# Second normalisation, gates and expert choice of most row tiles inside the last attention head

## The edit

- In the last head, tiles 0 to 5 get their statistics, normalisation and split between the score tiles, in two batches of three; 1/sqrt comes from a power on POOL and one Newton step on DVE. Tiles 6 and 7, 8 and 9, and 10 follow as batches with a square root on ACT.
- ACT makes the scaled rows and their high halves straight from acc with a scale and a bias; DVE subtracts. Tiles 0 to 5 are transposed by DMA, the others on TensorE.
- Gates of tiles 0 to 2 run before the attention product of tile 9, those of 3 to 9 after the product of tile 10, tile 10 last. Choice and rank are done for tiles 0 to 9, then for tile 10.
- The slot arithmetic takes block and row from the rank with a rounding constant, and adds the expert's base afterwards. The multiplication of `block_id` goes from POOL to DVE.
- Row stores to DRAM go to POOL's queue, tile by tile, and expert 3's load waits for them; expert 4 waits for two gathers, experts 5 to 7 are loaded in quarters, each after the last has landed.
- The transposes of x for blocks 2 on are issued by ACT.
- In head 0 each `mask_part` comes one place later, the first one after the projections of q, k and v.
- Buffers are laid out anew for this.

```diff
+            def row_turn(t):
+
+                sp.wait_ge(s["ynsp_lo"], t + 1)
+                sp.dma_start_transpose(ynT[:, t, :, :, :].rearrange("p s f n -> p (s f) n"),
+                                       ynsp[:, t, :, :].rearrange("p s d -> p (s d)")).then_inc(y_turned[t // 3], 16)
+
             sp.wait_ge(s["proj_done"], GROUPS * h + 12)
-            expert_in(0)
             for t in range(T):
                 turn(h, t)
+                if t == 0:
+                    sp.wait_ge(s["logits_done"], T * h + 1)
+                    expert_in(0)
                 if t == 2:
...
-            expert_in(2)
...
-            for a, b in ((0, 5), (5, T)):
-                sp.wait_ge(s["ynsp_lo"], b)
-                sp.dma_start(yn_rows[a * P:b * P, :].rearrange("(t p) d -> p t d", p=P), yn_tiles[:, a:b, :]).then_inc(s["yn_stored"], 16)
-            sp.dma_start(yn_rows[NP:N + P, :], yn_tiles[0:N + P - NP, 0, :]).then_inc(s["yn_stored"], 16)
-            sp.wait_ge(s["acc_done"], T * H + 1)
-            sp.dma_start(b2bc, b2.partition_broadcast(P)).then_inc(s["b2_loaded"], 16)
+                    sp.dma_start(b2bc, b2.partition_broadcast(P)).then_inc(s["b2_loaded"], 16)
+                if t == 6:
+                    row_turn(0)
+                if t == 7:
+                    row_turn(1)
+                    row_turn(2)
+            for k in range(3, EARLY):
+                row_turn(k)
+            sp.wait_ge(s["logits_done"], T * H)
+            for e in range(1, 3):
+                expert_in(e)
+            sp.wait_ge(s["yn_out"], 16 * (T + 1))
+            expert_in(3)
             experts_in(range(3))
-            for e in range(3, 5):
-                expert_in(e)
             sp.wait_ge(s["base_ready"], T)
             for rows, view in token_rows(out, acc[:, :, :]):
                 sp.dma_start(rows, view).then_inc(s["base_stored"], 16)
-            def x_turn(j):
-
-                sp.wait_ge(x_in[j % XR], 16 * (j // XR + 1))
-                sp.wait_ge(s["ex_h"], 2 * (j - 1))
-                sp.dma_start_transpose(xT[:, j % 2, :, :, :].rearrange("p s f n -> p (s f) n"), xb[:, j % XR, :]).then_inc(x_turned[j % 2], 16)
-
-            experts_in((3,))
-            expert_in(5)
-            experts_in((4,))
-            x_turn(2)
-            expert_in(6)
-            x_turn(3)
-            expert_in(7)
-            experts_in((5,))
-            x_turn(4)
-            experts_in((6,))
-            x_turn(5)
-            experts_in((7,))
-            for j in range(6, BLOCKS):
-                x_turn(j)
+            for j in range(2):
+                sp.wait_ge(x_in[j], 16)
+            expert_in(4)
+            sp.wait_ge(s["av_done"], T * H)
+            experts_in((3, 4))
+            for e in range(5, E):
+                for k in range(4):
+                    sp.dma_start(we[:, e, 2048 * k:2048 * (k + 1)], w_split[e * P:(e + 1) * P, k, :]).then_inc(expert_loaded[e], 16)
+                    sp.wait_ge(expert_loaded[e], 16 * (k + 1))
+                sp.sem_inc(s["experts_ready"], 1)
             sp.wait_ge(s["mixed"], 16 * BLOCKS)
 
 
...
-            pool.wait_ge(s["route_consts"], 7)
+            pool.wait_ge(s["route_consts"], 8)
             gp.tensor_tensor(ids[:, 0:T], ids[:, 0:T], rowok[:, :, 0], ALU.mult).then_inc(s["route_consts"], 1)
 
-            for k in range(2):
-                pool.wait_ge(s["block_hot_ready"], k + 1)
-                gp.tensor_tensor(block_id[:, k, :, :], block_hot[:, k, :, :],
-                                 ids[:, 0:T].unsqueeze(2).to_broadcast([P, T, BLOCKS]), ALU.mult).then_inc(s["block_id_ready"], 1)
+            for n, (a, b) in enumerate(((0, 3), (3, EARLY))):
+                pool.wait_ge(s["var2_done"], n + 1)
+                gp.tensor_tensor(rstd[:, a:b], std[:, a:b], minus_half[:, 0:b - a], ALU.pow).then_inc(s["guess2_done"], 1)
+            pool.wait_ge(s["turned_lo"], 16 * T * H)
+            for t in range(T):
+                pool.wait_ge(s["ynsp_lo"], t + 1)
+                rows = ynsp[:, t, :, :].rearrange("p s d -> p (s d)")
...
+            def batch_of(t):
+
+                return 1 + [a <= t < b for a, b in BATCHES].index(True)
+
+            def row_scaled(t):
+
+                act.wait_ge(s["rbias_ready"], batch_of(t))
+                if t >= 2:
+                    act.wait_ge(s["ynsp_lo"], t - 1)
+                A.activation(yn[:, t % 2, :], acc[:, t, :], ACT.Identity, bias=col(rbias, t), scale=col(rstd, t)).then_inc(s["yn_early"], 1)
+
+            def row_hi(t):
+
+                act.wait_ge(s["rbias_ready"], batch_of(t))
+                A.activation(ynsp[:, t, 0, :], acc[:, t, :], ACT.Identity, bias=col(rbias, t), scale=col(rstd, t)).then_inc(s["ynsp_hi"], 1)
+
+            def row_base(t):
+
+                act.wait_ge(s["base_scale_ready"], batch_of(t))
+                act.wait_ge(s["base_bias_ready"], batch_of(t))
+                if t < T - 1:
+                    act.wait_ge(s["yn_early"], t + 1)
+                else:
+                    act.wait_ge(s["yn_late"], 1)
+                act.wait_ge(s["ynsp_hi"], t + 1)
+                A.activation(acc[:, t, :], acc[:, t, :], ACT.Identity, bias=col(base_bias, t), scale=col(base_scale, t)).then_inc(s["base_ready"], 1)
+
+            def row_T_out(t):
+
+                act.wait_ge(s["ynT_done"], t - EARLY + 1)
+                if t >= 8:
+                    act.wait_ge(s["gates_done"], t - 7)
...
+                row_hi(t)
+            for t in range(3, EARLY):
+                row_base(t)
+            root(4, 8, 10)
+            for t in range(8, 10):
+                row_scaled(t)
+                row_hi(t)
+            root(5, 10, 11)
+            row_T_out(6)
+            row_T_out(7)
+            row_hi(10)
+            for t in range(8, T):
+                row_T_out(t)
+            row_base(6)
+            for t in range(7, T):
+                row_base(t)
             A.activation(act_dummy[:, 1:2], zero[:], ACT.Exp)
             act.wait_ge(s["gap_ready"], 1)
             A.activation(expgap, gap, ACT.Exp).then_inc(s["expgap_ready"], 1)
             A.activation(act_dummy[:, 2:3], zero[:], ACT.Gelu)
-            act.wait_ge(s["base_scale_ready"], 1)
-            act.wait_ge(s["base_bias_ready"], 1)
-            for t in range(T):
...
+            def x_turn(j):
+
+                act.wait_ge(x_in[j % XR], 16 * (j // XR + 1))
+                act.wait_ge(s["ex_h"], 2 * (j - 1))
+                A.dma_start_transpose(xT[:, j % 2, :, :, :].rearrange("p s f n -> p (s f) n"), xb[:, j % XR, :]).then_inc(x_turned[j % 2], 16)
+
             act.wait_ge(s["block_expert_ready"], 1)
             gelu(0, experts_of(A, 0)[0])
+            x_turn(2)
...
+                    if 4 * i + u + 3 < BLOCKS:
+                        x_turn(4 * i + u + 3)
...
+
+                dve.wait_ge(s["std2_done"], n - 2)
+                V.reciprocal(rstd[:, a:b], std[:, a:b]).then_inc(s["rstd2_done"], 1)
+
+            def ln_bias(n, a, b):
+
+                dve.wait_ge(s["rstd2_done"], n)
+                V.scalar_tensor_tensor(rbias[:, a:b], meanvar[:, a:b, 0], -1.0, rstd[:, a:b], ALU.mult, ALU.mult).then_inc(s["rbias_ready"], 1)
+
+            def ln_base(n, a, b):
+
+                V.tensor_scalar(base_scale[:, a:b], rstd[:, a:b], 1.0 / S_X, 1.0 / S_ACC, ALU.mult, ALU.add).then_inc(s["base_scale_ready"], 1)
+                dve.wait_ge(s["rbias_ready"], n)
+                V.tensor_scalar(base_bias[:, a:b], rbias[:, a:b], 1.0 / S_X, None, ALU.mult).then_inc(s["base_bias_ready"], 1)
+
+            def row_scaled(t):
+
+                dve.wait_ge(s["ynsp_lo"], t - 1)
...
+
+            def row_lo(t):
+
+                dve.wait_ge(s["ynsp_hi"], t + 1)
+                if t < T - 1:
+                    dve.wait_ge(s["yn_early"], t + 1)
+                else:
+                    dve.wait_ge(s["yn_late"], 1)
+                V.tensor_tensor(ynsp[:, t, 1, :], yn[:, t % 2, :], ynsp[:, t, 0, :], ALU.subtract).then_inc(s["ynsp_lo"], 1)
+
+            def top_two(g):
+
...
+                    V.tensor_tensor(one[:, k, a:b, :], iota_f[:, 0:E].unsqueeze(1).to_broadcast([P, b - a, E]),
+                                    idxf[:, a:b, k:k + 1].to_broadcast([P, b - a, E]), ALU.is_equal).then_inc(s["onehot_ready"], 1)
+                dve.wait_ge(s["onehot_ready"], 2 * n)
+                V.tensor_tensor(chosen[:, a:b, :], one[:, 0, a:b, :], one[:, 1, a:b, :], ALU.add).then_inc(s["chosen_ready"], 1)
+
+            def place(n, a, b, ranks):
+
+                dve.wait_ge(s["rank_done"], n)
+                V.tensor_tensor(pick[:, :, a:b, :], one[:, :, a:b, :], ranks.unsqueeze(1).to_broadcast([P, 2, b - a, E]), ALU.mult).then_inc(s["place_step"], 1)
+                dve.wait_ge(s["place_step"], 2 * n - 1)
+                V.tensor_reduce(rankp[:, :, a:b], pick[:, :, a:b, :], AX.X, ALU.add).then_inc(s["place_step"], 1)
+                dve.wait_ge(s["place_step"], 2 * n)
```

(226 more changed lines are left out.)

234 lines of the change are left out of this document (106 added, 128 removed).

## The program it belongs to

```python
x = x + gnn(layernorm(x), adj, adj, Wq, Wk, Wv, Wout)        # x: 1354 x 256
x = x + ffn(layernorm(x)[None], Wg, bg, W1, b1, W2, b2)[0]

# gnn, 8 heads of 256
q, k, v = x @ Wq, x @ Wk, x @ Wv
a = q k^T / 16 + adj + adj
a = where(adj == 0, -1e6, a); a = softmax(a); a = where(adj == 0, 0, a)
out = (a @ v, heads side by side) @ Wout

# ffn, 8 experts, 256 -> 1024 -> 256
g = x @ Wg + bg
top, idx = top_k(g, 2); scores = softmax(top)
y_e = gelu(x @ W1[e] + b1[e]) @ W2[e] + b2[e]
ffn = sum over the two of scores * y_idx + x
```

## Where the time went without the edit

| | before |
|---|---|
| time, median of 3 runs | 1058.1 us (1055.34 to 1059.62) |
| the profiled execution: its own time | 1058.55 us |
| its span | 1056.7 us |
| PE busy | 1004.1 us (95%) |
| DVE busy | 690.7 us (65%) |
| ACT busy | 463.5 us (44%) |
| POOL busy | 327.3 us (31%) |
| DMA moved, mean | 151.00 MB, 143 GB/s |

### One profiled run, no edit

One profiled execution on the slowest core, in us unless ns is written; L12 is line 12 of the kernel. 1 busy time (PEld: TensorE's weight loads), 2 busy tenths in 40 slices (PEclk: granted clock), 3 DMA queues, 4 the chain that ended last, 5 costly groups with the idle time before them and its releaser, 6 DMA issues.

```text
span 1056.7 us, 24170 instructions
## 1 busy us (share of the span) xinstructions
PE 1004.1 (95%) x9526; PEld 805.8 (76%) x9526; DVE 690.7 (65%) x1345; ACT 463.5 (44%) x784; POOL 327.3 (31%) x226
## 2 busy tenths in 40 slices
PE   5899999999999999999999999999999956999995
PEld 5766886698679767977697779767967745899995
DVE  6799746854686468547745875578457676666663
ACT  5544534543444345434444443444444471444332
POOL 0000055305620653064305421532240002455543
PEclk9999999999999999999999999999999976999998
DMA  9656637863877378637853784478467699644452
GB/s 343 250 101 111 97 116 153 164 116 125 150 151 132 98 153 165 132 95 162 161 112 111 155 157 108 114 149 160 108 168 113 110 343 348 153 78 71 77 78 31
DMA packets 308885, 151.00 MB, mean 143 GB/s; under 512 B 276776, under 2 KB 297662, under 8 KB 307624
## 3 DMA queue, kind: packets, MB, share of 16 engines
q1 hardware_dynamic: 298600, 125.07, 54.2%
q0 software_dynamic: 10176, 24.39, 9.1%
HBM read 56.96 MB, written 23.61 MB: 76 GB/s over the span
## 4 chain that ended last, share of the span: by engine, by line
PE 70%; DMA 16%; DVE 7%; issue 4%; ACT 2%; POOLq 0%; POOL 0%; SPq 0%; ACTq 0%; DVEq 0%
PE ps L1201 45%; PE ps L1286 14%; DMA out_dram<-arena 12%; PE ps L1291 7%; PE ps L1303 2%; DMA arena<-arena 2%; DMA out_dram<-acc 2%; DVE arena L861 1%; PE ps L1310 1%; DVE arena L843 1%; DVE arena L833 1%; DVE arena L906 1%; DVE arena L924 1%; DVE arena L904 1%; ACT acc L733 1%
## 5 line engine op out<-in xcount | busy, mean ns | idle before, releaser
L1201 PE MATMUL ps<-arena 128*128 128x169 f16 (+7 forms) x6570 | 706.7, 268 | 13.2 <-DVE arena L924 4.5
L1201 PEld LDWEIGHTS ps<-arena 128*128 128x128 f16 (+1 forms) x6570 | 527.3, 98 | 178.2 <-DVE arena L924 6.1
L650 ACT ACTIVATE arena<-arena,shift 128x1354 f32<-128x1354 f32 x88 | 125.5, 1426 | 214.4 <-DVE arena L861 170.2
L543 POOL TENSOR_TENSOR arena<-arena,wscale 128x1024 f32<-128x1024 f32 x32 | 64.2, 2007 | 390.0 <-DMA arena<-in_L_ffn_W_dram 304.2
L843 DVE CUSTOM_DVE_ANT_0 arena<-ps,arena 128x1354 f32<-128x1354 f32 x88 | 137.7, 1564 | 71.9 <-ACT arena L650 40.8
L1286 PE MATMUL ps<-arena 128*128 128x256 f16 x1554 | 181.7, 273 | 1.6 <-DMA arena<-arena 1.6
L625 ACT ACTIVATE arena<-ps 128x676 f16<-128x676 f32 (+4 forms) x132 | 99.3, 759 | 176.5 <-PE ps L1201 135.0
L1286 PEld LDWEIGHTS ps<-arena 128*128 128x128 f16 x1554 | 151.8, 98 | 23.2 <-DVE acc L895 1.8
L924 DVE SCALAR_TENSOR_TENSOR arena<-ps,arena 128x678 f16<-128x678 f32 (+3 forms) x120 | 106.6, 897 | 94.0 <-ACT arena L625 93.7
L663 ACT ACTIVATE arena<-arena 128x1354 f16<-128x1354 f32 x74 | 98.5, 1332 | 47.8 <-DMA arena<-arena 46.9
L861 DVE TENSOR_TENSOR arena<-arena 128x1354 f16<-128x1354 f32 x74 | 115.6, 1562 | 0.0
(11 more groups left out here) (158 smaller groups left out, 505.4 us busy)
## 6 DMA issues: line engine op xcount, KB each, us to landing
arena<-in_L_ffn_W_dram SPq DMA_DIRECT2D x32, 512.0 KB, 4.7
w_split_dram<-arena POOLq DMA_DIRECT2D x32, 512.0 KB, 5.0
arena<-w_split_dram SPq DMA_DIRECT2D x8, 2048.0 KB, 11.9
arena<-in_adj_dram SPq DMA_DIRECT2D x1, 4062.0 KB, 17.3
arena<-arena SPq DMA_TRANSPOSE x217, 3.7
arena<-in_L_gnn_Wk_dram SPq DMA_DIRECT2D x4, 512.0 KB, 6.7
arena<-in_L_gnn_Wq_dram SPq DMA_DIRECT2D x4, 512.0 KB, 9.5
arena<-in_L_gnn_Wv_dram SPq DMA_DIRECT2D x4, 512.0 KB, 12.6
```

The source lines that it names most:

```text
L543: gp.tensor_tensor(src, src, wscale[:].to_broadcast([P, 1024]), ALU.mult).then_inc(s["piece_scaled"], 1)
L650: A.activation(prob[:, 0:N], logits, ACT.Exp, bias=shift[:], scale=1.0 / HALF, accum_out=col(sums, t)).then_inc(s["exp_done"], 1)
L1201: last = M.matmul(dst, lhs(a), rhs(b), start=start and n == 0, stop=stop and n == 2)
```

## A guess before measuring

TensorE was taken to bound heads and expert blocks, so only stretches where it stands count. 2.5 + 5 - 1 + 1.5 - 0.5 = 7.5 us off 1058.1 gave 1050.6 us, range 1044.5 to 1058.

## Measured

Run time went up by 0.56%.

The changed kernel takes 1064.6 us (median of 6 runs, 1060.4 to 1066.8) against 1058.2 us for the kernel before (6 runs): ratio 1.0056, 95% interval 1.0039 to 1.0072. It is slower by 0.6%, where 1050.6 us and a faster kernel were forecast.

The account below looks back on a forecast made before the run.

Parts of the forecast that it names:

- Head 0, 2.5 us off for a mask moved behind the projections: Head 0: TensorE waits 2.79 us for a DVE split behind a mask; moving the mask behind the projections takes 2.5 us off.
- The work moved into the last head goes to ACT and DVE, which have room: Last head: the moved work runs on ACT and DVE beside a TensorE that never stands there; 0.5 us allowed as cost.
- The choice of experts 5 us sooner after the last product: From tile 10's attention product to the choice of experts: of 14.3 us, an estimated 5 go.
- From there to the slot list 1 us more: From choice to slot list, 10.1 us before: nothing goes, and the block_id multiplications coming to DVE cost 1 us.
- The gather 1.5 us shorter: From slot list to TensorE, 6.0 us among expert loads: with the loads held back, some 1.5 us less.
- The blocks keep TensorE's pace: Expert blocks: they keep TensorE's pace, so no term for them enters the sum.
- The strongest way to the other side: 27 blocks: ACT's transposing DMA holds up TensorE 0.5 us each, costing 13.5 us, giving 1064 us; slower by over 0.5%: 0.09.

## Afterwards

### Why the prediction was wrong

The main cause of the slower time: the change put two large loads among the tiles of the last head, 2 MB of expert 0's weights behind tile 0 and the 1 MB broadcast of b2 behind tile 2. The diff has both moves; the description of the change doesn't list them. TensorE waits there for the transposing DMAs of the probabilities, which SP issued right behind these loads. They took 8.3 and 7.0 us behind the loads instead of 3.6 to 3.8 us, TensorE stood 1.4 and 2.7 us, and its clock was granted at 0.91 instead of 1.00 in the 20 us around, which cost another 1.9 us. The last product of the head ended 4.2 us later than before. With these loads alone put into the kernel before, the time went from 1057.3 to 1062.7 us (ratio 1.0056, the same as of the whole change); with the b2 load alone moved ahead of the tiles in the changed kernel it went from 1064.6 to 1057.8 us (ratio to the kernel before 0.9997).

The Trainium skill, "DMA: Bandwidth & Descriptors", section "Issuing engines are not separate DMA queues", says that DMAs run on the same 16 DMA engines and interleave, whichever engine issued them. The trace agrees across queues: a gather issued by POOL took 8.4 us from the slot list to TensorE among loads issued by SP and 3.2 us without them, and with experts 5 to 7 issued at once by SP, a scatter issued by POOL kept the next one waiting 9.9 us. In the head, loads and transposes both come from SP, and no run tells whether a transpose shared the engines with the load or stood behind it in SP's queue.

Step by step:

- Head 0, 2.5 us off for a mask moved behind the projections: right within the measurement. Alone it gave 2.1 us (ratio 0.998, interval 0.8 to 3.4 us). The rows that the forecast quotes for it show the next mask, which runs behind the split; the one ahead of it ran at 34.31 and 35.22 for 0.87 and 1.57 us, so the reading holds.
- "The work moved into the last head goes to ACT and DVE, which have room"; 0.5 us allowed: this is the step that failed. For ACT and DVE it was right: with both loads moved out again, the normalisation inside the head stayed and the last product ended at 850.9, as with the masks moved alone (850.8). But the step counted engines' work and put the DMAs that moved with it at nothing, without a reason. In the changed kernel the product ended at 857.1, so the head cost 6.3 us against the 0.5 allowed.
- The choice of experts 5 us sooner after the last product: right, 9.5 us instead of 14.3, so 4.8 us.
- From there to the slot list 1 us more: 9.8 instead of 10.1 us, so 1.3 us better than said.
- The gather 1.5 us shorter "with the loads held back": wrong in sign. It took 8.4 us instead of 6.0. Only expert 3 was held, until the row stores had landed; it went out at 875.5 and the store of the base at 876.1, just ahead of the first gather at 876.7. Experts 1 and 2 went out at 857.5 instead of 848.5. With the base store and experts 2 to 4 really held back until the first rows were there, the rows took 3.2 us, but then these transfers met the first blocks, and the kernel took 1066.9 us.
- The blocks keep TensorE's pace, so nothing for them: off by 3.4 us. In the profiled executions it took 176.8 us from the first gathered rows to the end of the span, 173.4 before. With only b2 moved it was 174.7 us, with the same orders of loads in that stage. In the changed kernel TensorE stood 1.3, 0.8 and 1.4 us ahead of matmuls at 921.6, 931.0 and 934.8, during the quarter loads; with only b2 moved no stop from 900 on was longer than 0.5 us. Why it stood there is open, and so that part of the gain from moving b2 is not explained.
- The strongest way to the other side was a transposing DMA on ACT's queue in each block, 1064 us. The time came out there by chance, as the cause shown lies elsewhere: with both loads out of the head and all these transposes still on ACT's queue, the stretch from the first rows to the end took 173.8 us against 173.4 before, so the 13.5 us that this rival needs were not there. A small cost of that queue was not tried by itself.

Added up from the profiled executions, relative to the kernel before: the masks 2.1 us off, the last head 6.3 on, the choice 4.8 off, the slot list 0.3 off, the gather 2.4 on, the blocks 3.4 on, together 4.9 us longer. Against the 7.5 us forecast that is a miss of 12.4 us: 5.8 in the last head, 3.9 in the gather and 3.4 in the blocks, less what the smaller terms give. So the misplaced loads are the largest term, and without them the kernel would still not have reached 1050.6 us: it took 1056.9.

What remains open: with the loads out of the head, the slot list was ready at 869.9 and TensorE had its rows at 879.2, 4.1 us sooner than before, and that execution's span was 3.7 us shorter; yet over ten runs this kernel was not faster than the kernel before (ratio 1.0013, interval 0.9988 to 1.0038).

### What to carry to other kernels

When a change moves work, list the DMAs that move with it and ask of each which waited-for DMA runs beside it: here 1 MB in the wrong place, the broadcast of b2, was the difference between 1064.6 and 1057.8 us. Put bulk loads where TensorE waits for no DMA (here ahead of the head's tiles), and where no such place is left, try pacing them: here quarters, each issued after the last had landed, took 1064.6 us where whole loads took 1072.8. Before you hold loads back for a latency that is on the path, look at what the stage behind needs: here it won 5.2 us at the first gather and lost more in the blocks.

### What the runs showed of the hardware

- A transposing DMA of 128 rows by 1408 fp16 values took 3.5 to 3.8 us in the last head with no large load beside it. Over four kernels it took 7.9 to 8.5 us issued behind a 2 MB load, and in three of them 6.9 to 7.0 us behind a 1 MB broadcast.
- SP's time for issuing such a transpose rose too: about 1.4 us by itself, 3.8 and 4.3 us beside the loads. The low half of tile 1 was issued 3.8 us behind its high half, where it had been 1.8 us before.
- After a wait of 2.7 us TensorE's clock was granted at 0.50, the lower of its two levels (1.2 GHz), from 816.3 to 818.6 and at 1.00 again from 819. With the part before 816.3 that cost 1.9 us, so the stop cost 0.7 of its own length again. After the wait of 1.4 us in the same head the clock stayed at 1.00.
- A gather of 128 rows took 3.2 us from the slot list to TensorE with the DMA engines nearly clear (busy share 0.13 in the 10 us from 865), and 5.9 to 9.3 us among loads of 2 MB. In the case of 9.3 us the row stores had landed late, and the first gather was issued 1.2 us behind the list instead of 0.3.
